# Reordering the end of the first attention: back transpose, ternary steps, chunk 0 normalization and key products

## The edit

VectorE does the last two steps of the fourth ternary group after the eighth batch's attention rows, one ahead of the first gate product and one behind it. TensorE transposes the eighth batch back before the output product, and does that product in four single pieces with the transposes of chunk 1 after the first and the key products later. Chunk 0 of the normalization ahead of the feed-forward layer goes from VectorE to ScalarE, with one more small product on GpSimd and one on VectorE. The key copies are spread on ScalarE, and the counts and banks of the matmuls that only keep the clock up change.

```diff
-                3: [(2, k) for k in range(4)], 4: [(2, 4), (2, 5)], 6: [(3, k) for k in range(4)], 7: [(3, 4), (3, 5)]}
+                3: [(2, k) for k in range(4)], 4: [(2, 4), (2, 5)], 6: [(3, k) for k in range(4)]}
...
-ACT_NORMS = [(0, 0), (0, 1), (5, 0)]
+ACT_NORMS = [(0, 0), (0, 1), (2, 0), (5, 0)]
...
-            for j in range(H1 * NC):
+            def copy_keys1(j):
                 h, c = divmod(j, NC)
                 act.wait_ge(k1_full, j + 1)
                 act.activation(k1t[:, h, cols(c)], bank[j], ACT.Copy).then_inc(k1_done, 1)
...
+            copy_keys1(0)
             slot0_copy(tern[:, 0, :], 0)
+            copy_keys1(1)
+            norm_rows(2, 0)
             xt_high(2, [0])
+            copy_keys1(2)
+            copy_keys1(3)
             preload(ACT.Silu)
             xt_high(2, [1])
...
             for step in range(3):
                 attention_rows(B - 1, step)
+            ternary_weights(3, 4)
...
-            for r in chunk_pairs(0):
-                gate_output(r)
+            gate_output(0)
+            ternary_weights(3, 5)
             xt_low(1, [1])
+            gate_output(1)
             gated_residual(0)
             norm_stats(2, 0, x_rows, EPS_LN)
             for r in chunk_pairs(1):
                 gate_output(r)
             gated_residual(1)
-            norm_rows(2, 0, x_rows)
             norm_stats(2, 1, x_rows, EPS_LN)
...
             pe.wait_ge(exp_done, B * KT)
+            back_transpose(B - 1, 3 * NG)
             pe.wait_ge(xt_lo[1], KT)
-            rows_product(wo_full, 4, lambda k: w0_part(W_O, k), range(0, B // 4))
-            back_transpose(B - 1, 3 * NG)
...
             pe.wait_ge(w1_lo, 1)
-            keys1([0])
+            attention_output(0)
             transposes(1, norm_out, (att_done, lambda c: BPC * (c + 1)), range(1, NC))
-            keys1([1])
+            attention_output(1)
+            keys1(0)
             pe.wait_ge(xt_lo[1], KT * NC)
-            rows_product(wo_full, 4, lambda k: w0_part(W_O, k), range(B // 4, B // 2))
-
-            keys1(range(2, H1 * NC))
-            pe.wait_ge(k1_done, H1 * NC)
-            keep_clock(3, bank[3], w1h[:, 0:CH])
+            attention_output(2)
+            attention_output(3)
+            for j in range(1, H1 * NC):
+                keys1(j)
+            pe.wait_ge(k1_done, 2)
+            keep_clock(4, bank[1], w1h[:, 0:CH])
             transposes(2, norm_out, (xn_ready[2], lambda c: BPC * (c + 1)), range(0, 1))
-            keep_clock(5, bank[3], w1h[:, 0:CH])
+            pe.wait_ge(wo_done, 1)
+            keep_clock(6, bank[4], w1h[:, 0:CH])
+
+            def second_rows2():
+                pe.wait_ge(k1_done, H1 * NC)
+                transposes(2, norm_out, (xn_ready[2], lambda c: BPC * (c + 1)), range(1, NC))
```

More of the change, by code:

```diff
@@ L1208, in _, with attention_output, keys1 @@
             pe.wait_ge(exp_done, B * KT)
+            back_transpose(B - 1, 3 * NG)
             pe.wait_ge(xt_lo[1], KT)
-            rows_product(wo_full, 4, lambda k: w0_part(W_O, k), range(0, B // 4))
-            back_transpose(B - 1, 3 * NG)
[L1214 to L1217, removed]
+            def attention_output(r):
+                rows_product(wo_full, 4, lambda k: w0_part(W_O, k), range(r, r + 1))
+            def keys1(j):
+                h, c = divmod(j, NC)
+                pe.matmul(bank[j], wh1(w1, h), ct[:, h, cols(c)], start=True, stop=True).then_inc(k1_full, 1)
             pe.wait_ge(w1_lo, 1)
-            keys1([0])
+            attention_output(0)
             transposes(1, norm_out, (att_done, lambda c: BPC * (c + 1)), range(1, NC))
-            keys1([1])
+            attention_output(1)
+            keys1(0)
             pe.wait_ge(xt_lo[1], KT * NC)
-            rows_product(wo_full, 4, lambda k: w0_part(W_O, k), range(B // 4, B // 2))
-            keys1(range(2, H1 * NC))
-            pe.wait_ge(k1_done, H1 * NC)
-            keep_clock(3, bank[3], w1h[:, 0:CH])
-            transposes(2, norm_out, (xn_ready[2], lambda c: BPC * (c + 1)), range(0, 1))
-            keep_clock(5, bank[3], w1h[:, 0:CH])
+            attention_output(2)
[4 more added lines that the diff above has]
+            keep_clock(4, bank[1], w1h[:, 0:CH])
+            transposes(2, norm_out, (xn_ready[2], lambda c: BPC * (c + 1)), range(0, 1))
+            pe.wait_ge(wo_done, 1)
[3 more added lines that the diff above has]
+                transposes(2, norm_out, (xn_ready[2], lambda c: BPC * (c + 1)), range(1, NC))
             def ffn(f, xt, units, passes, weights, rows_free, other_chunks, chunk_done=None):
@@ L1324, in mean_squares @@
                 mm.then_inc(ms_full, 1)
-            ffn(fs[0], 2, (HT0 // 2, 4), 2, ternary, (wo_done, B // 2), lambda: transposes(
-                2, norm_out, (xn_ready[2], lambda c: BPC * (c + 1)), range(1, NC)), mean_squares)
+            ffn(fs[0], 2, (HT0 // 2, 4), 2, ternary, (wo_done, B // 2), second_rows2, mean_squares)
             for j in V1_ORDER:
```

## The computation

```python
x = x + cross_attention(_layernorm(x), ctx, mask, ...)   # 16 heads; gate * (softmax(q k) v @ wo.T)
x = x + ternary_ffn(_layernorm(x), w_gate_up, w_proj)    # weights rounded to -1, 0, 1 times a group scale; silu; rms norm
x = x + retention(_layernorm(x), ctx, ctx, Wh, ...)      # K = ctx @ Wh, V = ctx @ Wh; scores summed over the batch
x = x + nvfp4_ffn(_layernorm(x), packed weights, ...)    # 2048 wide, gelu
```

## Baseline

| what | before |
|---|---|
| median of 3 runs | 374.21 us (373.64 to 374.47) |
| profiled execution, its own time | 371.5 us |
| its span in the trace | 369.7 us |
| TensorE matmul, busy | 322.7 us (87%) |
| VectorE, busy | 275.7 us (75%) |
| ScalarE, busy | 152.9 us (41%) |
| GpSimd, busy | 104.7 us (28%) |

### Profiler output for the unedited kernel

The page is one execution under the profiler, slowest core; times in us unless marked ns, Lnnn a source line. Parts: engine busy times, 40 slices in busy tenths (PEclk is TensorE's granted clock), DMA queues, the critical chain, the costliest instruction groups (busy, mean ns, idle before and its releaser), DMA issues.

```text
span 369.7 us, 5957 instructions
## 1 busy us (share of the span) xinstructions
PE 322.7 (87%) x2256; PEld 265.2 (72%) x2256; DVE 275.7 (75%) x486; ACT 152.9 (41%) x224; POOL 104.7 (28%) x77
## 2 busy tenths in 40 slices
PE   7859895868678999989957758999999999999995
PEld 5757764546556788877843646888888888888884
DVE  1596997885598788879695996776759495777764
ACT  3655569999146454533422116312121221312130
POOL 1084442220022444453550511303030303213030
PEclk9989999999999999999996999999999999999999
DMA  7900022110023000000002000202020201200003
GB/s 232 365 3 0 2 86 87 48 40 2 2 71 99 4 0 0 0 2 1 0 4 83 0 3 0 85 2 85 0 87 0 88 17 68 67 18 0 0 0 113
DMA packets 7101, 16.29 MB, mean 44 GB/s; under 512 B 808, under 2 KB 3240, under 8 KB 7080
## 3 DMA queue, kind: packets, MB, share of 16 engines
q1 hardware_dynamic: 5304, 14.56, 12.4%
q10 hardware_dynamic: 1776, 1.44, 1.2%
HBM read 14.95 MB, written 1.05 MB: 43 GB/s over the span
## 4 chain that ended last, share of the span: by engine, by line
PE 60%; DVE 23%; issue 9%; ACT 5%; POOL 3%; DVEq 0%; ACTq 0%; POOLq 0%
PE ps L1241 12%; PE ps L1242 12%; PE ps L1245 8%; PE ps L1257 6%; PE ps L1258 6%; PE ps L1260 4%; DVE stats L672 2%; DVE mx L739 2%; PE ps L995 2%; PE ps L997 2%; PE ps L996 2%; PE ps L1015 2%; DVE xtl L695 2%; PE ps L1003 1%; ACT xn L451 1%
## 5 line engine op out<-in xcount | busy, mean ns | idle before, releaser
L852 DVE TENSOR_TENSOR mid<-ps,gact 128x512 f32<-128x512 f32 x48 | 33.1, 690 | 42.4 <-PE ps L1245 34.7
L388 POOL TENSOR_TENSOR sll<-wf,slh 128x1536 fp32r<-128x1536 f32 x9 | 31.8, 3535 | 104.2 <-ACT slh L412 104.2
L632 ACT ACTIVATE gact<-ps 128x512 f32<-128x512 f32 x32 | 19.2, 600 | 90.8 <-PE ps L1245 90.8
L1241 PE MATMUL ps<-xth,slh 128*128 128x512 f32 x128 | 50.7, 396 | 0.0
L1242 PE MATMUL ps<-xtl,slh 128*128 128x512 f32 x128 | 50.6, 395 | 0.0
L1245 PE MATMUL ps<-xth,sll 128*128 128x512 f32 x128 | 50.5, 395 | 0.0
L1257 PE MATMUL ps<-slh,hidh 128*128 128x256 f32 x128 | 36.2, 282 | 0.1
L1258 PE MATMUL ps<-slh,hidl 128*128 128x256 f32 x128 | 36.0, 281 | 0.0
L1260 PE MATMUL ps<-sll,hidh 128*128 128x256 f32 x128 | 36.0, 281 | 0.0
L858 DVE TENSOR_TENSOR hidl<-mid,hidh 128x512 fp32r<-128x512 f32 x48 | 34.2, 712 | 1.7
L313 POOL TENSOR_TENSOR rs<-va,mhalf 128x4 f32<-128x4 f32 x10 | 10.3, 1026 | 80.5 <-DVE va L678 80.5
(11 more groups left out here) (180 smaller groups left out, 777.6 us busy)
## 6 DMA issues: line engine op xcount, KB each, us to landing
packed<-in_packed SPq DMA_DIRECT2D x9, 384.0 KB
scl<-in_scl SPq DMA_DIRECT2D x9, 384.0 KB
traw<-in_tern SPq DMA_DIRECT2D x4, 768.0 KB, 4.3
ct<-in_ctx SPq DMA_DIRECT2D x2, 512.0 KB, 7.1
x<-in_x ACTq DMA_DIRECT2D x2, 512.0 KB, 12.5
out<-x SPq DMA_DIRECT2D x4, 256.0 KB, 2.3
w<-in_w SPq DMA_DIRECT2D x1, 768.0 KB, 8.9
w<-in_w SPq DMA_DIRECT2D x1, 640.0 KB, 10.2
```

The source lines that it names most:

```text
L388: pool.tensor_tensor(sll[:, slot, :, :], wf[:, :, :], slh[:, slot, :, :].bitcast(F32), ALU.subtract).then_inc(f["slot_ready"], 1)
L852: dve.tensor_tensor(mid[:, u % 2, :], bank[2 * (u % 2) + 1], gact[:, u % 2, :], ALU.mult).then_inc(f["pair_free"], 1)
L1241: pe.matmul(out, wts[0], xth[:, e, cols(c)], start=(e == 0), stop=False)
```

## Timing with the edit

Faster: a run takes 1.0% less time than it did.

The changed kernel took 370.10 us (median of 4 runs, 369.54 to 372.25) against 374.34 us for the kernel before (4 runs, 373.64 to 374.64). The ratio is 0.9897 with a 95% interval of 0.9852 to 0.9942: 4.2 us less, and by the interval between 2.2 and 5.5 us less. Executions over 1.5% above the fastest of their kernel are left out of every ratio in this document, which leaves out four of the kernel before.

A forecast was written before the change was run, and what follows sets the result against it. VectorE and the handoffs around it were taken to set the order up to the second chunk's normalization. 5.0 - 1.9 + 1.4 - 0.7 = 3.8 us saved, with later layers following, gave 370.4 us, range 369.0 to 371.9.

The forecast's parts named there:

- The first term: First attention's end: the eighth batch's rows end near 96.2 us instead of near 101.2, 5.0 us earlier.
- The second term: From those rows to the second chunk's normalization end, VectorE: ternary steps +1.9 us, chunk 0 rows -1.4, new waits about 0.7.
- 0.7 us of waits: VectorE before the second chunk's normalization ends: handoffs around ScalarE's chunk 0 rows cost about 0.7 us in new waits.
- The ternary steps were counted in full on both sides: VectorE's last two ternary steps, 0.96 us each, leave the path ahead of the eighth batch's rows and return behind (+1.9).
- Giving chunk 0's rows to ScalarE: Normalization before the first feed-forward layer: VectorE loses 1.4 us of rows, ScalarE does them in 2.08 us.
- moving them adds nothing: Key products and their copies end ahead of the bank's next use, so moving them was put at no gain.
- The sum: Gain up to the end of the second chunk's normalization: 5.0 - 1.9 + 1.4 - 0.7 = 3.8 us.
- the later layers move up as a whole: Feed-forward layers and second attention follow on dependencies alone, so they should keep the whole 3.8 us.
- The way to the other side: First feed-forward layer's start: clock falls, 5 us of matmuls take twice as long, eating the 3.8, giving 375.4 us; slower 0.04.

## Looking back

### Why the prediction was right, and where a step of it missed

The forecast was 370.4 us and the kernel took 370.1 us. The measured gain is only known to lie between 2.2 and 5.5 us, so a hit within 0.3 us is finer than these runs can tell. The main cause of the gain is that the eighth batch of the first attention gets its rows 5.0 us earlier, mostly because TensorE transposes it back ahead of the output product, and that the work behind it was ordered so that most of this survives. With the back transpose alone put behind half the output product again, those rows came 3.1 us later (7.30 us after the last exponential, against 4.16 in the changed kernel and 9.18 before), and the stretch from the last exponential to the end of the normalization ahead of the first feed-forward layer took 22.7 us, against 19.5 us in the changed kernel and 23.4 us before. So 3.15 of the 3.83 us that the stretch lost need this move. The other 1.9 of the 5.0 us come from the two ternary steps that no longer stand ahead.

The pieces hang on one another: put back one at a time, the back transpose, the key products, the ternary steps and the chunk 0 rows cost the stretch 3.15, 1.77, 1.04 and 0.28 us, which is 6.24 us together and more than the 3.83 us that all of them brought. So none of these is the share of a piece in the gain.

- The first term was 5.0 us: rows of the eighth batch near 4.2 us after the last exponential instead of 9.2. Measured: 4.16 and 9.18, so 5.02 us.
- The second term was what comes back between those rows and the end of the normalization: 1.9 us of ternary steps less 1.4 us of chunk 0 rows plus 0.7 us of waits, 1.2 us in all. Measured: that part went from 14.18 to 15.37 us, so 1.19 us. From start to start the two steps took 1.73 us and the rows had taken 1.30 us, a small product was added (0.08 us), and VectorE's waits grew from 0.18 to 0.87 us, all of it for ScalarE's split. The forecast took its 0.7 us of waits from no row, so that the part came out this close is in part luck.
- The ternary steps were counted in full on both sides, 1.9 us off ahead and 1.9 us on behind, so nothing in the end. Put back ahead alone, they made the stretch 1.04 us longer: the eighth batch's rows came 1.25 us later, and behind those rows only 0.21 us was saved, since the steps fill holes there, of 0.94 and 0.37 us when they are gone.
- Giving chunk 0's rows to ScalarE was counted as 1.4 us less 0.7 us of waits. With these rows alone put back on VectorE the stretch was only 0.28 us longer, so the term was too large by about 0.4 us. The time of that kernel, 0.9847 of the kernel before against 0.9897 for the changed one, with intervals that overlap, gives no reason to prefer ScalarE.
- The step that missed was "moving them adds nothing", of the key products. The forecast looked only at when their bank is needed next: that they come later costs nothing, but that they no longer stand in the way was put at nothing too. With products and copies put back alone, the stretch grew by 1.77 us. About 1.03 us of it is the second pair's output product standing behind two key products; 0.74 us came after that, with TensorE at its lower clock level. The sum came out all the same, because it took the order behind the eighth batch's rows as free of this delay without pricing it; that is luck.
- The back transpose alone, in the kernel before, shows that the order behind it is needed: it shortened the stretch by 0.88 us with the clock held, and lengthened it by 0.67 us in the profiled execution where the clock fell, while ten timed runs of that second kernel were about 1.8 us under the kernel before. The division of the output product into four pieces was not taken alone, nor were the counts of the matmuls that only keep the clock up.
- The forecast said that the later layers move up as a whole. Their dependencies did, but in the two profiled executions the part behind the stretch took 255.3 us against 254.3. In the wait ahead of the second feed-forward layer the granted clock was 0.63 where it had been 1.00. The part ahead of the stretch, which nobody changed, took 1.63 us longer, 1.2 us of it between 19 and 38 us, where the clock was 0.82 against 0.91. For these two reasons the spans of the profiled executions differ by only 1.2 us, while the medians differ by 4.2 us. That the medians differ by 0.4 us more than the stretch lost is within their interval, and nothing here assigns it.
- The way to the other side was a fall of the clock as the first feed-forward layer starts. In the changed kernel it did not come: TensorE idled 1.32 us there and was granted 1.00 from 106 to 114 us. With the key products and their copies put back it idled 2.61 us at that place and was granted 0.50 between 108 and 110 us. So such a fall can come there, and its cost in that execution was 0.74 us, not the 5 us that was feared.

The Trainium skill, page "TensorE: Matmul & The Clock Gate", section "Part 1: The HAM clock gate", says that the gate knows two states, 1.2 and 2.4 GHz, and that the number of matmuls that run cold differs between runs of one kernel. This case agrees: the output product's matmuls of 256 columns started 0.21 us apart where the granted clock was 0.50 and 0.12 us apart where it was 1.00, and between 19 and 38 us, where all the kernels here run the same program, their profiled executions were granted 0.82, 0.91 or 1.00.

### What to carry to other kernels

Where two engines pass work back and forth, look for the short step that the other engine waits for and see whether it stands behind a long one that nobody waits for yet; moving it is worth only what the next in-order queue lets through, so follow it to the end of the stretch. Work that can go anywhere, like the ternary steps, belongs where its engine waits, and there it costs less than its length. When whole times move by microseconds with the clock, compare a stretch with fixed ends in each trace, and check the granted clock before reading a difference outside it.

### What the runs showed of the hardware that was not expected

- An idle stretch of TensorE did not decide by its length alone whether the clock fell, in the one profiled execution that each kernel has. The kernel before idled 2.91 us ahead of its half product and ran that product 0.12 us apart. With the back transpose moved alone it idled 1.83 and then 0.36 us around four transposes, and the product's matmuls were 0.21 us apart from the sixth on. Eight matmuls on zeros in the first gap kept it at 0.12 us. With the key products put back it idled 2.61 us ahead of chunk 0's transposes, and those ran at a granted clock of 0.50. Why the longest of these gaps did not bring the clock down stays open.
- The small product on 128x4 on GpSimd that ScalarE's rows need took 0.69 us in the changed kernel at 106.45, where the same operation took 0.20 us at 20.38 and at 220.78. VectorE's 128x512 additions ran beside it at that time, as they did in the runs with the ternary steps and with the key products put back, where it took 0.68 us; the cause was not tested.
